# A graph network layer: the order of VectorE's work in the third quad of a group, and the place of a register load

### What is the reference?

```
layer_input = relu(bn(relu(layernorm(x))))
msg  = relu(bn(layer_input[node_in] @ w1 + b1))
kern = (relu(edge_input @ kw1 + kb1) @ kw2 + kb2).reshape(-1, H + 1, H)
msg  = einsum('ejk,ek->ej', kern[:, 1:, :], msg) + kern[:, 0, :]
update = segment_sum(msg * edge_weight[:, None], node_out, num_segments=N)
update = relu(bn(update))
out = x + bn(update @ w2 + b2)
```

### Which lines change?

In the third quad of a group (not the last group) the second outer product and both half selection matrices are issued behind the four additions. The copy of the fourth quad's places and the load of the next 17 move from the start of the fourth quad to the end of the third. Other quads keep their order.

```diff
                         qi, t0 = g * GQ + q, g * GT + q * QT
                         outers = 2 if not last or q < GQ - 2 else 1 if q == GQ - 2 else 0
 
-                        at = places(q * QT)
-                        if q == GQ - 1 and not last:
-                            load_places(g * GT + GT)
+                        loads = q == GQ - 2 and not last
+                        if q < GQ - 1 or last:
+                            at = places(q * QT)
+                        else:
+                            at = after
                         for t in range(QT):
                             add(at[t], qi, q, t, first and q == 0)
-                            if t % HT == 0 and t // HT < outers:
+                            if t % HT == 0 and t // HT < outers and not (loads and t):
                                 outer(t0 + 2 * QT, qi + 2, q + 2, t // HT, HT if outers == 2 else 1)
-                            if t % HT == 1 and not last:
+                            if t % HT == 1 and not last and not loads:
                                 one_hot(qi + GQ, q, range(t - 1, t + 1))
+                        if loads:
+
+                            outer(t0 + 2 * QT, qi + 2, q + 2, 1)
+                            one_hot(qi + GQ, q, range(0, 2))
+                            one_hot(qi + GQ, q, range(2, NC))
+                            after = places((q + 1) * QT)
+                            load_places(g * GT + GT)
                         if first and first_sweep and q == 0:
                             mark_far()
```

### What did one profiled run look like?

One profiled execution on the slowest core, in us unless ns is written; L12 is line 12 of the kernel. 1 busy time (PEld: TensorE's weight loads), 2 busy tenths in 40 slices (PEclk: granted clock), 3 DMA queues, 4 the chain that ended last, 5 costly groups with the idle time before them and its releaser, 6 DMA issues.

```text
span 119.7 us, 4853 instructions
## 1 busy us (share of the span) xinstructions
PE 107.7 (90%) x1681; PEld 89.6 (75%) x1681; DVE 92.1 (77%) x319; ACT 61.3 (51%) x216; POOL 70.0 (58%) x76
## 2 busy tenths in 40 slices
PE   6994899699999999999989989999999999997940
PEld 2332339589997996898789779968989999995910
DVE  6479999775969977996999599599969959864020
ACT  3978566987563665463356527435723334331020
POOL 8558104636777776777877777777777776000000
PEclk9999999999999999999999999999999999999995
DMA  3998984930124941992497286222122222000203
GB/s 68 383 322 278 422 297 105 411 115 22 44 49 88 380 144 44 337 375 78 84 398 280 63 305 227 49 66 49 44 56 59 48 45 64 12 3 5 77 14 97
DMA packets 6381, 17.97 MB, mean 150 GB/s; under 512 B 1462, under 2 KB 2224, under 8 KB 5716
## 3 DMA queue, kind: packets, MB, share of 16 engines
q1 hardware_dynamic: 3954, 13.21, 30.5%
q0 software_dynamic: 1888, 3.87, 12.6%
q10 hardware_dynamic: 514, 0.56, 1.6%
HBM read 16.87 MB, written 0.77 MB: 147 GB/s over the span
## 4 chain that ended last, share of the span: by engine, by line
PE 51%; DVE 17%; issue 12%; ACT 9%; DVEq 7%; ACTq 1%
PE pa L998 16%; PE pf L965 14%; DVE am L708 8%; PE pr L929 7%; PE pa L1001 4%; ACT am L410 3%; DVE rhs L684 3%; DVE oh L669 3%; PE pr L835 2%; PE pr L845 2%; DVEq L694 2%; DVEq L708 1%; DVEq L684 1%; PE pa L877 1%; ACT L409 1%
## 5 line engine op out<-in xcount | busy, mean ns | idle before, releaser
L394 POOL DMA_INDIRECT sg<-m_table,gidx x59 | 61.2, 1038 | 27.2 <-issue 15.5
L489 ACT ACTIVATE sm<-pf,par 128x64 f32<-128x64 f32 x128 | 29.7, 317 | 38.7 <-PE pf L965 36.4
L708 DVE TENSOR_TENSOR am<-am,pa 128x140 f32 x129 | 38.1, 296 | 12.1 <-PE pa L1001 7.8
L684 DVE TENSOR_TENSOR rhs<-rq,wa 128x264 f32<-128x264 f32 (+1 forms) x65 | 27.5, 427 | 2.1 <-ACT rq L475 1.7
L965 PEld LDWEIGHTS pf<-m,oh 125*128 125x128 bf16 x768 | 26.4, 100 | 1.9 <-issue 1.8
L965 PE MATMUL pf<-m,oh 125*128 125x64 bf16 x768 | 27.6, 193 | 0.0
L669 DVE TENSOR_TENSOR oh<-srcb,nid 125x512 bf16<-125x512 int16 (+1 forms) x60 | 26.2, 437 | 0.2
L998 PE MATMUL pa<-rhs,sm 128*128 128x132 f32 x128 | 22.2, 296 | 1.6 <-DVE am L708 1.1
L998 PE MATMUL pa<-rhs,sg 128*128 128x132 f32 x130 | 22.5, 295 | 0.3 <-DMA sg<-m_table,gidx 0.3
L998 PEld LDWEIGHTS pa<-rhs,sg 128*128 128x128 f32 x130 | 17.1, 190 | 4.9 <-issue 4.3
L1001 PEld LDWEIGHTS pa<-wsel,rq 128*128 128x128 f32 x130 | 19.7, 190 | 0.0
(11 more groups left out here) (112 smaller groups left out, 71.9 us busy)
## 6 DMA issues: line engine op xcount, KB each, us to landing
ea<-in_ea_t SPq DMA_DIRECT2D x5, 1024.0 KB, 4.7
ea<-in_ea_t SPq DMA_DIRECT2D x6, 512.0 KB, 9.2
srcb<-in_src_row SPq DMA_DIRECT2D x3, 512.0 KB, 5.6
sg<-m_table,gidx POOLq DMA_INDIRECT x59
kbd<-in_kmat SPq DMA_DIRECT2D x3, 288.0 KB
srcb<-in_src_row SPq DMA_DIRECT2D x2, 256.0 KB, 9.7
xs<-in_x SPq DMA_DIRECT2D x1, 448.0 KB
out_x<-h SPq DMA_DIRECT2D x2, 224.0 KB
```

The costliest lines, as they stand in the source:

```text
L394: pool.indirect_dma_start(out=sg[:, slot, t, :], out_offset=None, in_=table, in_offset=bass.IndirectOffsetOnAxis(ap=gidx[:, t0 + t:t0 + t ...
L489: ins = nc.scalar.activation(sm[:, pq, t, b, :], pf[:, pq, t * H:(t + 1) * H], ACT.Copy, scale=par[:, ds(tile + t, 1), b])
L684: nc.vector.tensor_tensor(rhs[:, q % 2, at], rq[:, q % GQ, at, 0:C1].unsqueeze(3).to_broadcast([P, tiles, C1, HALVES]), wa[:, ds(t0 + h * ...
L708: nc.vector.tensor_tensor(win, win, got.rearrange("p (c a) -> p c a", a=HALVES), ALU.add).then_inc(added, 1)
```

### How long did it take before?

| | |
|---|---|
| median of 3 | 121.17 us (121.1 to 123.08) |
| profiled execution | 121.56 us, span 119.7 us |
| busy, share of the span | PE 90%, DVE 77%, POOL 58%, ACT 51% |
| PE and DVE busy, 37 to 46 us | 9.00 and 7.61 of 9.00 us |
| PE and DVE busy, 46 to 82 us | 34.27 and 31.89 of 36.00 us |
| PE and DVE busy, 82 to 107 us | 24.85 and 20.99 of 25.00 us |
| L708 `add`, 129 | 296 ns each |
| L684 `outer`, 65 | 427 ns each |
| L669 `one_hot`, 60 | 437 ns each |
| TensorE clock | full speed in all but the last slice |

### What did the forecast say?

The prediction took VectorE to bound the kernel from 46 to 82 us, TensorE before and from 82 to 107 us. Loads on the path added 0.3 to 1 us: 121.2 + 0.5 = 121.7 us, range 120.2 to 122.7.

### Did it help?

The kernel now needs 1.0% more time.

| | before | after |
|---|---|---|
| median of 6 | 121.45 us (121.1 to 123.08) | 122.5 us (122.37 to 123.01) |
| span of the profiled execution | 119.7 us | 120.6 us |
| DVE busy in all | 92.1 us | 93.2 us |
| PE and DVE busy, 46 to 82 us | 34.27 and 31.89 us | 33.81 and 31.77 us |
| PE and DVE busy, 82 to 107 us | 24.85 and 20.99 us | 24.58 and 21.44 us |

The time is 1.0101 of before, 95% interval 1.0077 to 1.0124: about 1.2 us slower, within 2% but clear of the noise. (Ratios leave out slow executions, those over 1.5% above the fastest of their kernel, so they can differ a little from the ratio of the medians.)

The account below looks back on a forecast made before the run.

Parts of the forecast that it names:

- The load isn't hidden by being put behind more work: VectorE's third quad: the load hides behind work formerly done in the additions' shadow, so the quad grows 0.1 to 0.2 us.
- The fourth addition starts 0.1 us earlier: VectorE's third quad: without fillers, additions follow at 0.5 instead of 0.55 us, so the fourth starts 0.1 us earlier.
- Issuing two more operations ahead of the load costs 0.2 to 0.3 us: VectorE's queue: issuing the outer product and extra matrix before the load costs about 0.2 to 0.3 us, an estimate.
- the sum for one group: VectorE's third quad: earlier fourth addition against extra issue ahead of the load, 0.1 to 0.2 us longer per group.
- Three loads on the path, perhaps two ahead of it; elsewhere TensorE's work covers it: Loads of groups 2 to 4, perhaps two earlier, pass the loss on: 0.3 to 1 us more; elsewhere TensorE covers it.
- the forecast of no change by 2%: Whole kernel: 121.7 us expected, chance 0.88 of staying within 2% of before.
- The slower way: Late outer product and matrices hold TensorE up in all seven groups, 0.5 us each: 124.7 us; chance 0.06 slower by over 2%.
- The faster way: Queue hands over three fillers quickly, load hides whole, groups fall to TensorE's pace: 118.5 us; chance 0.06 faster by over 2%.

### Why was the prediction near and its sum too small?

The main cause of the measured outcome: the third quad of each group became 0.22 us longer on VectorE, 3.69 us in place of 3.47, and in six groups (1 to 6) this reached the end: 0.19 to 0.24 us in each, 1.29 in all, against 1.23 at the last addition and a time about 1.2 us longer. TensorE's wait for additions carried five of these losses on (its last product came 1.02 us later), VectorE's own row of work the sixth. The 0.22 us have two terms. Without fillers, the waits of the third and of the fourth addition for the one before stand open: the third and fourth additions start 0.43 to 0.45 us after their forerunners, where an independent operation starts 0.21 us after, and this adds 0.47 us to the work. The load of 17 places of 1.35 us then stands behind more queued work, so the idle time at it shrinks from 1.19 to 0.94 us.

- **"The load isn't hidden by being put behind more work": right.** The queue of VectorE (its sequencer) runs only a little ahead of the engine. It can hand over the second outer product and the matrices only when it has passed the wait for the third addition. The load starts 0.56 us after the fourth addition in place of 0.13, and leaves 0.94 us idle. The copy of four places and the load themselves didn't move: at the end of the third quad and at the start of the fourth they are at the same point of VectorE's program. All that changed is the order of three operations ahead of them.
- **"The fourth addition starts 0.1 us earlier": right for the queue, half of what the engine shows.** Additions followed at 0.44 us and not at 0.5, so it started 0.21 us earlier (1.44 us after the first, before 1.65). The queue's step for it came only 0.10 us earlier (1.33, before 1.43), since before the change the addition, already handed over, waited on the engine for the outer product ahead of it.
- **"Issuing two more operations ahead of the load costs 0.2 to 0.3 us": nearly right.** From the fourth addition to the load it took 0.43 us more. Of that, 0.32 are the queue's two steps more, 0.16 each (with one operation more, the matrices alone moved, it was 0.16 in all), and 0.11 only say that the addition starts sooner behind its own step. So the sum for one group holds in the queue's terms: 0.32 - 0.10 = 0.22 us, just over the 0.1 to 0.2 that was forecast.
- **"Three loads on the path, perhaps two ahead of it; elsewhere TensorE's work covers it": wrong, and the larger error.** Six groups paid. The chain that ended last in the kernel before runs on TensorE from 82 us, and TensorE was busy for 24.85 of 25 us there; but VectorE's operations follow each other there too, in pairs of 0.55 us, with only the idle time at the load between them. The two engines ended level: before, the last addition started 1.81 us behind the last of the TensorE products that it adds up, the same 1.81 as in both kernels with few loads, where TensorE sets the end; after, it was 2.02. A chain can name only one of them. The test: with the new order in groups 5 and 6 alone, both behind 82 us, the kernel took 0.41% more (0.17 to 0.65), 0.5 us, and each of these groups was 0.21 us longer. The sum should have been 6 x 0.22 = 1.3 us, where 0.5 was forecast. The measured 122.5 us lay inside the range of 120.2 to 122.7 by 0.2 us: the forecast of no change by 2% rested on a sound price for one group, but not on the right number of groups, and a loss this small left room for that.
- **The slower way, "late outer products and matrices hold TensorE up": not seen.** TensorE's waits in the kernel after are for additions (2.1 us, before 1.1), none for an outer product or a matrix. With all but two of the eight loads taken out (so that most tiles were added at another group's places), the new order took 118.9 us and the old about 119.5; a loss by late fillers would have stayed. TensorE's granted clock fell for a while in the profiled execution of the old order, which makes the pair weaker; but ahead of that fall TensorE took 22.53 us for nine quads in the old order and 22.54 in the new one.
- **The faster way, "the load hides whole, 118.5 us": the prize was about right, the way isn't open.** 118.9 us was reached only by leaving the loads out. And TensorE's pace of 9.8 us a group isn't what stands behind VectorE alone: eight fetches of GpSimd, a group's, took 10.30 us, and with the loads out TensorE had to wait for one of them once, 1.49 us.

With only the two half matrices behind the additions, and the outer product at its old place, the third quad was 3.53 us long and the time 0.30% above before (0.02 to 0.58). So the smaller part of the reordering costs less, 0.06 us in this quad against 0.22.

The Trainium skill, "VectorE: DVE Perf Modes", section "The DRAIN you can't avoid", says of eight copies that a semaphore after each costs nothing over the row without, since the next operation waits for the engine's pipe in any case; it adds that an operation that isn't held starts earlier. The traces here show that second case, in which a wait does cost: independent operations start 0.21 us after an addition of 0.29, ones that wait for it 0.43 to 0.45 us after.

What stays open: what the order of before would gain with few loads while the clock stays up, for the one profiled execution of it had the fall; and how much of what is left there is GpSimd's.

### What carries over to other kernels?

Work that an in-order queue hands over between two dependent operations is cheap: here a filler made an addition's 0.44 us into 0.55, so it cost 0.11. Taken out from between them, it cost about 0.34 us. Before such work is saved up to stand in front of a long queue instruction, add what it hid at its old place (here 0.47 us) and set it against what it can hide at the new one (0.25 us). And where the chain of waits names one engine, look whether a second one works without gaps beside it: a delay of the second can reach the end too, as it did here.

### What was not expected of the hardware?

A load of 17 registers from SBUF takes VectorE's queue 1.34 to 1.36 us in the groups, and its length doesn't depend on what the engine still has to do: 1348 ns median with one matrix in the engine, 1350 ns with three operations. The next addition starts 0.35 us after its end before and 0.34 after. What is queued covers only a part of it: 0.50 us before (65.23 to 65.73), and 0.75 us after (76.75 to 77.50), though the three fillers take 1.10 us (76.40 to 77.50). The queue reaches the load when the first of them has run for 0.35 us, since each of the two operations ahead of it costs the queue 0.16 us.
